# The tail of the flow stage in another order, and routing weights that travel with the rows

## What was changed

The weights now travel with the rows. `best_two` stores the difference of the two best logits (`gap_of`) instead of the logits, ACT makes both weights from it as sigmoids straight into the row (`tokens_weighted`), and a row carries both expert numbers and both weights. In the row stage DVE keeps, of each row, the weight that belongs to the block's expert (`kept`, one value of two is zero), ACT adds the two values (`rows_weighted`) and multiplies by the sum as it takes the results out, one block at a time. The exponential, `odds` and `tok_w` are gone, and the mixing is two 128x1024 additions per batch (in two halves for batch 0).

The flow stage's end is in another order. `split` stands before the second Laplacian operation, and the last two splits are both in the last step. The first table covers CUT = 5 batches, FIRST_NB = 32 blocks, and 39 blocks are late; the total count is copied in `slots_of`. On PE `ranks(6)` follows the routing of batch 7, and `ranks(7)` follows the first `gate_up`. On DVE the first `rows_low` comes before `best_two(7)` and `slots_of(7)`. SP reloads a row buffer when ACT has made the weight of the block before in it, and reloads a `picks` buffer when the whole batch is mixed.

The diff, cut to its core:

```diff
-    TOKEN, CHOICE = H, H + 1
+    TOKEN, CHOICE, WEIGHT = H, H + 1, H + 3
     CAP = T + P
-    CUT = B - 2
+    CUT = B - 3
...
                 if n >= UNROLL:
                     sp.wait_ge(rowT_psum, step_of[n - UNROLL] + 1)
-                    sp.wait_ge(dst_ready, n - UNROLL + 1)
+                    sp.wait_ge(row_w_ready, n - UNROLL + 1)
...
                 pool.wait_ge(u_ready, n + 1)
                 pool.wait_ge(slots_set, n + 1)
+                pool.wait_ge(weights_set, n + 1)
...
                 weights_rounded(n)
+                if n >= 3:
+                    tokens_weighted(n - 2)
                 if last is not None:
                     transposed(*last)
                 if after is not None:
                     flow_begun(*after)
+                if n == 1:
+                    tokens_weighted(0)
+
+            def tokens_weighted(n):
+                a.wait_ge(gap_set, n + 1)
+                a.activation(flow[:, n % FS, :, WEIGHT], gap_of[:, n % 2, :], ACT.Sigmoid)
+                a.activation(flow[:, n % FS, :, WEIGHT + 1], gap_of[:, n % 2, :], ACT.Sigmoid,
+                             scale=-1.0).then_inc(weights_set, 1)
...
             transposed(B - 1, 1, 0)
-            a.wait_ge(odds_step, 1)
-            a.activation(odds[:, 1], odds[:, 0], ACT.Exp).then_inc(odds_ready, 1)
+            tokens_weighted(B - 2)
...
+            def rows_weighted(g):
+                for n in steps[g]:
+                    a.wait_ge(dst_ready, n + 1)
+                    a.activation(row_w[:, n:n + 1], kept[:, n, 0:1], ACT.Identity,
+                                 bias=kept[:, n, 1:2]).then_inc(row_w_ready, 1)
...
-                a.activation(outs[:, first:first + len(blocks), :].rearrange("p b h -> p (b h)"),
-                             bank[6 + g % 2][:, 0:len(blocks) * H], ACT.Copy).then_inc(outs_ready, 1)
+                a.wait_ge(row_w_ready, blocks[-1] + 1)
+                for i, n in enumerate(blocks):
+                    op = a.activation(outs[:, n % UNROLL, :], bank[6 + g % 2][:, i * H:(i + 1) * H], ACT.Copy,
+                                      scale=row_w[:, n:n + 1])
+                op.then_inc(outs_ready, 1)
 
             rows_rounded(0)
+            tokens_weighted(B - 1)
...
                 if g + 1 < STEPS:
                     rows_rounded(g + 1)
+                if g < STEPS:
+                    rows_weighted(g)
...
             straight(B, 2, step_a)
-            ranks(B - 2)
             u_transposed(B - 1)
             route(B - 1)
-            ranks(B - 1)
+            ranks(B - 2)
...
                 if g < STEPS:
                     gate_up(g, 0)
+                if g == 0:
+                    ranks(B - 1)
...
                 if n >= 3:
                     slots_of(n - 2)
+                if n == B - 1:
+                    split(n)
...
+                if n >= 2:
+                    split(n - 1)
                 dve.wait_ge(pair_read, n + 1)
                 dve.wait_ge(lap_ready, 2 * n + 2)
...
-                if n == CUT + 1:
+                if n == B - 1:
                     first_blocks()
                 if n >= 2:
-                    split(n - 1)
                     best_two(n - 1)
...
-                if n == 14:
-                    dve.wait_ge(odds_ready, 1)
-                    then(dve.tensor_scalar(odds[:, 2], odds[:, 1], 1.0, None, ALU.add))
-                    then(dve.reciprocal(tok_w[:, 0, :], odds[:, 2]))
-                    then(dve.tensor_tensor(tok_w[:, 1, :], odds[:, 1], tok_w[:, 0, :], ALU.mult))
...
             slots_of(B - 2)
-            best_two(B - 1)
-            slots_of(B - 1)
-            then(dve.tensor_copy(ends_of(COUNT), total_bank[(B - 1) % 2]))
-            split(B - 1)
...
                     at = rows[:, n % UNROLL]
+                    dve.scalar_tensor_tensor(out=kept[:, n, :], in0=at[:, CHOICE:CHOICE + 2],
+                                             scalar=block_is[:, n:n + 1], in1=at[:, WEIGHT:WEIGHT + 2],
+                                             op0=ALU.is_equal, op1=ALU.mult)
...
+            rows_low(0)
+            best_two(B - 1)
+            slots_of(B - 1)
             dve.wait_ge(gu_bias_loaded, 16)
-            rows_low(0)
...
-                            op = dve.scalar_tensor_tensor(out=X[:, n * TB + t, 0:H], in0=picks[:, s, t, c, :],
-                                                          scalar=tok_w[:, c, n * TB + t:n * TB + t + 1],
-                                                          in1=X[:, n * TB + t, 0:H], op0=ALU.mult, op1=ALU.add)
...
+                    xn = X[:, n * TB:(n + 1) * TB, 0:H][:, own]
+                    dve.tensor_tensor(xn, xn, picks[:, s, own, 0, :], ALU.add).then_inc(mix_step, 1)
+                    dve.wait_ge(mix_step, n + 1 + (part if n == 0 else 1))
+                    op = dve.tensor_tensor(xn, xn, picks[:, s, own, 1, :], ALU.add)
```

More of the change, by code:

```diff
@@ L159, in adaln_ffn_kernel @@
             base_f = sb("base_f", [P, E])
-            odds = sb("odds", [P, 3, NT])
+            kept = sb("kept", [P, NB, 2])
+            row_w = sb("row_w", [P, NB])
             blk_f = sb("blk_f", [P, NB])
-            blk_past = sb("blk_past", [P, FIRST_NB, E])
-            blk_at = sb("blk_at", [P, FIRST_NB])
+            blk_past = sb("blk_past", [P, LATE_NB, E])
+            blk_at = sb("blk_at", [P, LATE_NB])
             pad_row = sb("pad_row", [P, W])
@@ L308, in adaln_ffn_kernel @@
         index_step = sem("index_step")
-        top_ready = sem("top_ready")
+        gap_set = sem("gap_set")
+        weights_set = sem("weights_set")
         hi_ready = sem("hi_ready")
@@ L325, in adaln_ffn_kernel @@
         dst_ready = sem("dst_ready")
-        odds_step = sem("odds_step")
-        odds_ready = sem("odds_ready")
+        row_w_ready = sem("row_w_ready")
         experts_ready = sem("experts_ready")
@@ L690, in finish_down @@
                     wait_count(a, outs_stored[n % UNROLL], 16 * (n // UNROLL))
-                first = blocks[0] % UNROLL
-                a.activation(outs[:, first:first + len(blocks), :].rearrange("p b h -> p (b h)"),
-                             bank[6 + g % 2][:, 0:len(blocks) * H], ACT.Copy).then_inc(outs_ready, 1)
+                a.wait_ge(row_w_ready, blocks[-1] + 1)
[3 more added lines that the diff above has]
+                op.then_inc(outs_ready, 1)
             rows_rounded(0)
+            tokens_weighted(B - 1)
             for g in range(STEPS + 2):
@@ L1225, in best_two @@
                 dve.wait_ge(index_step, n + 1)
-                dve.tensor_copy(top[:, ds(n * TB, TB), :], best[:, :, 0:2]).then_inc(top_ready, 1)
+                wait_count(dve, weights_set, n - 1)
+                dve.tensor_tensor(gap_of[:, n % 2, :], best[:, :, 0], best[:, :, 1], ALU.subtract).then_inc(gap_set, 1)
                 then(dve.tensor_copy(top_f[:], best_i[:, :, 0:2]))
-                dve.tensor_copy(flow[:, n % FS, :, CHOICE], top_f[:, :, 0])
+                dve.tensor_copy(flow[:, n % FS, :, CHOICE:CHOICE + 2], top_f[:])
                 then(dve.tensor_tensor(pick[:], expert_f[:].unsqueeze(1).unsqueeze(1).broadcast_to([P, 2, TB, E]),
@@ L1241, in best_two @@
                     dve.tensor_copy(chosen_by[:, (n + 1) % 2, :, 0], so_far[:, n % 2, :, TB]).then_inc(carried, 1)
+            COUNT, PADDED, END, ONE, JUMP, FULL, TAKEN, AT, ROOM, BIG = range(10)
+            ends_of = lambda i: ends[:, i, :]
             def slots_of(n):
                 dve.wait_ge(ranks_psum, n + 1)
+                if n in (CUT - 1, B - 1):
+                    then(dve.tensor_copy(ends_of(COUNT), total_bank[n % 2]))
                 then(dve.tensor_tensor(placed[:], pick[:],
@@ L1249, in slots_of @@
                 dve.tensor_copy(slots[:, n], slots_f[:]).then_inc(slots_set, 1)
-            COUNT, PADDED, END, ONE, JUMP, FULL, TAKEN, AT, ROOM, BIG = range(10)
-            ends_of = lambda i: ends[:, i, :]
             def rounded_down(plus, into):
@@ L1261, in first_blocks @@
                 dve.memset(ends_of(ONE), 1.0)
-                dve.wait_ge(ranks_psum, CUT)
-                then(dve.tensor_copy(ends_of(COUNT), total_bank[(CUT - 1) % 2]))
                 rounded_down(0, FULL)
@@ L1460, in mix_of @@
             def mix_of(n):
-                s = n % YR
-                for h in range(2):
-                    dve.wait_ge(y_loaded[h][s], 16 * (n // YR + 1))
-                    for c in range(2):
-                        for t in range(h * HALF, (h + 1) * HALF):
-                            op = dve.scalar_tensor_tensor(out=X[:, n * TB + t, 0:H], in0=picks[:, s, t, c, :],
-                                                          scalar=tok_w[:, c, n * TB + t:n * TB + t + 1],
-                                                          in1=X[:, n * TB + t, 0:H], op0=ALU.mult, op1=ALU.add)
-                        if (h, c) != (1, 1):
-                            op.then_inc(mix_step, 1)
-                        if c == 0:
```

(10 more changed lines are left out.)

28 lines of the change are left out of this document (12 added, 16 removed).

## The program it belongs to

```python
u = zX * lap_x(x) + zY * lap_y(x) + zR * x * (1 - x)          # second differences, reflected ends
logits = u @ router_weight                                     # 8 experts
top_vals, top_idx = top_k(logits, 2)
scores = softmax(top_vals)                                     # two weights per token
gu = u @ gate_up_proj[e] + gate_up_proj_bias[e]                # for the two chosen experts
gate = min(gu[..., ::2], 7);  up = clip(gu[..., 1::2], -7, 7)
down = ((up + 1) * gate * sigmoid(1.702 * gate)) @ down_proj[e] + down_proj_bias[e]
x = x + sum over the two experts of scores * down
hidden = tanh(x @ W1 + b1);  s = hidden @ v                    # then a masked softmax over the batch
pooled = softmax(mask(s)) @ x / count                          # mask by the batch's type
x = x + (fp8(pooled) @ kernel) + bias
```

## Baseline

| | us |
|---|---|
| median of 3 runs | 470.6 (469.38 to 470.79) |
| the profiled execution | 472.21 |
| its span | 470.5 |
| flow stage, to the first transposes of rows | 0 to 114.28 |
| row stage, to the last result taken out of PSUM | 114.28 to 331.07 |
| mixing, from its first operation to the last batch's transposes | 338.37 to 373.23 |
| the rest | to 470.5 |
| busy, whole span: PE / DVE / ACT / POOL | 365.5 / 342.7 / 212.0 / 166.7 |

### Its profile

The page is one execution under the profiler, slowest core; times in us unless marked ns, Lnnn a source line. Parts: engine busy times, 40 slices in busy tenths (PEclk is TensorE's granted clock), DMA queues, the critical chain, the costliest instruction groups (busy, mean ns, idle before and its releaser), DMA issues. The chain is left out here.

```text
span 470.5 us, 8320 instructions
## 1 busy us (share of the span) xinstructions
PE 365.5 (78%) x2222; PEld 303.8 (65%) x2222; DVE 342.7 (73%) x845; ACT 212.0 (45%) x364; POOL 166.7 (35%) x186
## 2 busy tenths in 40 slices
PE   0968768542999889999899999998179849788771
PEld 0857657531777778777687888886145437778660
DVE  5677997755577778777777778886399944787882
ACT  3624444210333334333343344444056537689872
POOL 4035777767323433333333333444400005012121
PEclk9979997755799999999999999999759978799987
DMA  6986523335434423333333223211499300023536
GB/s 208 364 276 218 212 97 107 108 110 188 129 118 118 118 92 93 95 93 92 94 93 93 85 89 92 66 52 50 163 387 351 128 1 0 1 45 51 86 53 126
DMA packets 41325, 58.13 MB, mean 124 GB/s; under 512 B 6462, under 2 KB 30914, under 8 KB 41154
## 3 DMA queue, kind: packets, MB, share of 16 engines
q1 hardware_dynamic: 31106, 36.62, 24.8%
q0 software_dynamic: 10176, 20.98, 15.2%
HBM read 31.15 MB, written 27.34 MB: 124 GB/s over the span
## 5 line engine op out<-in xcount | busy, mean ns | idle before, releaser
L594 POOL DMA_INDIRECT y_rows<-outs,slot_dst x71 | 70.1, 987 | 138.4 <-ACT outs L692 125.9
L574 POOL DMA_INDIRECT regions<-flow,slots x64 | 68.0, 1062 | 46.6 <-DVE slots L1249 28.6
L913 PE MATMUL gu_banks<-gu_hi,rowT_hi 128*128 x142 | 60.1, 423 | 1.6 <-DVE rowT_lo L1328 1.6
L1340 DVE TENSOR_TENSOR gu_sum<-gu_banks,gu_bias 128x512 f32<-128x512 f32 x71 | 48.3, 687 | 16.2 <-PE gu_banks L913 3.6
L913 PE MATMUL gu_banks<-gu_lo,rowT_hi 128*128 x142 | 56.9, 400 | 0.0
L913 PE MATMUL gu_banks<-gu_hi,rowT_lo 128*128 x142 | 56.6, 399 | 0.0
L1328 DVE TENSOR_TENSOR rowT_lo<-bank,rowT_hi 128x512 fp32r<-128x512 f32 (+1 forms) x37 | 24.8, 670 | 35.0 <-ACT rowT_hi L674 35.0
L679 ACT ACTIVATE gelu<-gu_sum 128x512 f32<-128x512 f32 (+1 forms) x37 | 22.8, 615 | 59.1 <-DVE gu_sum L1348 59.1
L684 ACT ACTIVATE actT_hi<-bank 128x512 fp32r<-128x512 f32 (+1 forms) x37 | 21.5, 581 | 42.5 <-PE bank L943 42.5
L913 PE MATMUL bank<-dn_hi,actT_hi 128*128 x142 | 39.9, 281 | 0.0
L913 PE MATMUL bank<-dn_lo,actT_hi 128*128 x142 | 39.7, 280 | 0.0
(11 more groups left out here) (314 smaller groups left out, 964.0 us busy)
## 6 DMA issues: line engine op xcount, KB each, us to landing
rows<-regions SPq DMA_DIRECT2D x71, 136.0 KB, 2.1
picks<-y_rows SPq DMA_DIRECT2D x16, 512.0 KB, 7.5
X<-in_x SPq DMA_DIRECT2D x8, 512.0 KB, 7.2
gu_lo<-in_L_ffn_gate_up_proj SPq DMA_DIRECT2D x8, 512.0 KB, 7.6
out<-X SPq DMA_DIRECT2D x7, 512.0 KB, 6.7
out<-ffn_sum POOLq DMA_DIRECT2D x7, 512.0 KB, 5.6
dn_lo<-in_L_ffn_down_proj SPq DMA_DIRECT2D x8, 256.0 KB, 7.9
gu_bias<-_L_ffn_gate_up_proj_bias SPq DMA_DIRECT2D x1, 2048.0 KB, 10.7
```

The lines of the kernel that those rows point to most:

```text
L574: pool.indirect_dma_start(out=regions, out_offset=bass.IndirectOffsetOnAxis(ap=slots[:, n, c, t:t + 1], axis=0), in_=flow[:, n % FS, t, :] ...
L594: pool.indirect_dma_start(out=y_rows, out_offset=bass.IndirectOffsetOnAxis(ap=slot_dst[:, m:m + 1], axis=0), in_=outs[:, m % UNROLL, :], i ...
L913: mm = pe.matmul(acc, left[:, cols], right[:, ds(expert), part, :].rearrange("p e f -> p (e f)"), start=(not begun and part == 0 and left ...
L1340: dve.tensor_tensor(gu_sum[:, :, i * I:(i + 1) * I].unsqueeze(1), gu_banks[:, 2 * (g % 2) + i].rearrange("p (o i two) -> p o two i", o=1, ...
```

## Measured

The edit saved 2.6% of the run time.

The changed kernel takes 458.03 us (median of 4 runs, 456.22 to 460.28) against 470.25 us before on the same chip (4 runs, 469.38 to 470.79): a ratio of 0.974 with a 95% interval of 0.970 to 0.979, 12.2 us less. The forecast was 456.8, 13.8 less. The profiled execution took 457.77 us, its span 456.1.

A forecast was written before the change was run, and what follows sets the result against it. An order of waits at the flow stage's end, with only POOL over half busy, was the hole to close. Terms -15.4 + 0.6 + 4.5 - 3.5 = -13.8 us took the 470.6 median to 456.8 us; range 451 to 464.

The forecast's parts named there:

- the row stage: Row stage: added `kept` operations and late tables, less one step's table work, cost +4.5 us, bounds -1 and +9.
- The start of the row stage: End of the flow stage: reordered waits on PE, DVE and SP let rows be transposed 15.4 us earlier.
- POOL's: Flow stage: earlier slots from DVE let POOL's second batch start up to 1.8 us sooner; half taken.
- `ranks(7)`: First row steps on PE: added wait for `best_two(7)` behind the first `rows_low`, 0 to 3 us, taken as 0.6.
- `kept` in table steps: Row steps with table work: two `kept` on DVE add 0.26 us to each of 19 steps, 4.9 us.
- The step that lost its table work: Row stage, step n = 14 that made the weights: falls from 6.44 to 5.21 us, 1.2 us less.
- `kept` in plain steps: Row steps bound by PE: `kept` fills DVE's 0.25 us idle; some 0.5 us where steps are a little short.
- ACT's additions at nothing: Row stage on ACT: two weights and half-wise results per step are covered by idle waiting for PE, cost nothing.
- The rival in which ACT joins the loop: Row stage: ACT's additions pass its 1.22 us idle and lengthen every step, 486 us, slower than before; chance 0.04.
- The rival in which PE hides `kept`: Row stage: takes the additions for free, -1 instead of +4.5 us, 451.3 us; chance 0.14.
- The mixing: Mixing: two 128x1024 additions replace eight operations, PE becomes the bound at 3.9 us per batch, 3.5 us less.
- The rival of a start tied to POOL: Row stage start: loads useful only before POOL's scatters, rows start at 106.3, 463.6 us; chance 0.11.

The follow-up runs named there:

- The three edits undone singly: Changed kernel with one edit undone each: CUT back at B - 2, 464.56 us; weight splits back in place, 463.94 us; `ranks(6)` ahead of batch 7's routing again, 461.1 us.

## Review

### Why the prediction was right, and where its sizes were off

The mechanisms were in the main those forecast, and the time lies 1.2 us from the forecast, inside its range. That it lies so near is in part luck. In the traces the start came out 1.0 us better than its term and the row stage 2.1 worse, and 1.65 us less stand in the first and the last line of the table, where nothing was forecast.

- **The start of the row stage** was put at -15.4 and is -16.4 once the 1.0 us of the execution is taken off. The term that was too small is POOL's: half of 0 to 1.8 us was taken, and nearly all of it came (gap 3.64 to 1.75 us, undone with the splits). The three edits undone singly cost 6.5, 5.9 and 3.1 us of time. That this adds up to 15.5, near the 16.4 of the trace, does not show their shares: the waits end side by side, and no run undid two edits at once. SP's first load came at 92.74, where 93 was forecast, but not for the reason given: the scatters were over 1.8 us earlier, since POOL had gained as well, and the block table released SP.
- **`ranks(7)`** was put at 0.6 and waits 0.24 us; the first three steps grew by 0.88 in all, part of it their `kept`.
- **`kept` in table steps**: 19 x 0.26 = 4.9 against 4.80 measured over 18; one of the steps counted has table work that nothing waits for and is as short as a plain one. A table step pays 0.30 us against the run without `kept` and 0.24 for the second `kept`, on both sides of the 0.26. The Trainium skill (VectorE: DVE Perf Modes, the section on the TRN2 errata) with its fixed 150 cycles or so per instruction would have made it an estimated 6.0; the start-to-start distance in the trace decides. The step that lost its table work: -1.2 against -1.03.
- **`kept` in plain steps** is the term that was too small: some 0.5 us forecast, 1.51 measured. The slack was read from DVE's idle of 0.25 us before `actT_lo`, "which is just what `kept` fills". But `kept` stands ahead of `act`, and `act` has a nearer deadline, PE's transposes of it; the slack there was some 0.14 us (from the doubled `kept`). DVE still idles 0.18 us before `actT_lo` in the changed kernel, so `kept` did not fill that gap. PE's idle does not show the wait for `act`, its weight loads do.
- **ACT's additions at nothing**: 458.27 us without them. They take 0.47 us for two weights and 0.24 for the halves (0.84 against 0.60), 0.71 per step, at the low end of the 0.70 to 1.22 given. The rival in which ACT joins the loop is out: at two 128x1 weights and two halves per step ACT still idled a microsecond before `actT_hi`. The rival in which PE hides `kept` is out by the run without it.
- **The mixing**: -3.5 against -3.56, and +3.6 on going back (+3.2 in the time).
- The rival of a start tied to POOL describes what remains if CUT is left as it was (464.56 us; the rival said 463.6, with rows from 106.3, where 104.74 was measured).
- **The range**: its good end, "-16.5 + 1 - 4.5", is not the sum of the bounds given for the terms, which would be -16.3 - 1 - 6.6, or 446.7 us instead of 451. Nothing measured comes near either.
- The prediction called the table steps "a loop of DVE and ACT" and priced what the change adds to it. It did not ask why the loop is that long. What a table step loses when its table work is moved, 1.01 us, is about four times the price of `kept`, and most of it stood in the same trace: in the long step of the earlier trace rows, 0.78 us of idle lay on DVE between the last operation on the weights and the next bias sum. Further on, two steps in a row have two 128x32 operations at that place; in the first nothing waits for them, in the second DVE waits for the last one, and only there is the idle (DVE before the change):

```profile
171.97 0.19 DVE L1312 TENSOR_TENSOR tok_w<-odds,tok_w 128x32 f32<-128x32 f32 x1
172.94 0.69 DVE L1340 TENSOR_TENSOR gu_sum<-gu_banks,gu_bias 128x512 f32<-128x512 f32 x1 [0.78 <-DVE tok_w L1312]
...
267.04 0.24 DVE L1418 TENSOR_SCALAR place<-place,kind_col 128x32 f32<-128x32 f32 x1
267.18 0.68 DVE L1340 TENSOR_TENSOR gu_sum<-gu_banks,gu_bias 128x512 f32<-128x512 f32 x1
...
272.29 0.23 DVE L1423 TENSOR_SCALAR spread<-place,kind_col 128x32 fp32r<-128x32 f32 x1
273.29 0.69 DVE L1340 TENSOR_TENSOR gu_sum<-gu_banks,gu_bias 128x512 f32<-128x512 f32 x1 [0.78 <-DVE spread L1423]
```

Both of these sums load a register first. The first step took 5.25 us, the second 6.03.

### What to carry to other kernels

Slack is measured at the nearest consumer: for an operation put ahead of others in a queue, look at who waits for the next results in that queue, weight loads included, and not at the next idle time of the engine itself. Where DVE here waited for its own small operation and then had a register to load, the idle behind the operation, mostly 0.78 us, cost more than the operation itself; such work belongs where the engine waits for somebody else anyway, or where no register load follows.

### What was not expected of the hardware

In the last single-block steps PE's granted clock fell to the lower of its two levels (1.2 GHz) in three of the twelve executions of the changed kernel and its variants, and stayed at the upper in the others. The stretch of 7 us up to the last result shows a mean of 0.85 in the changed kernel and 1.00 with `kept` behind `act`, where the stretch runs 0.9 us past the last result, at 318.50 (columns as in the earlier trace rows):

```profile
314.00:321.00 7.00, 4.90 (x27) 3.76 (x25) 3.12 (x9) 2.55 (x8) 4.01 (x4) 0.85 0.07 25
```
```profile
312.40:319.40 7.00, 4.40 (x28) 3.37 (x27) 3.01 (x9) 3.00 (x8) 3.97 (x4) 1.00 0.07 25
```

ACT's last `outs` then waits 2.50 us for PE instead of 1.73, as it did before the change. The runs with CUT and the mixing undone show 0.86 there, the one with `ranks` undone 1.00. That is 0.8 of the +7.2 us in the table above. Since nine of the twelve go without it, it is put down to the execution and not to the change; the changed kernel itself has one profiled execution.
